# Reordered recurrent steps, and the bound on the own weight's exponent made by ScalarE

**Profiler page.** The page is one execution under the profiler, slowest core; times in us unless marked ns, Lnnn a source line. Parts: engine busy times, 40 slices in busy tenths (PEclk is TensorE's granted clock), DMA queues, the critical chain, the costliest instruction groups (busy, mean ns, idle before and its releaser), DMA issues.

```text
span 965.2 us, 11330 instructions
## 1 busy us (share of the span) xinstructions
PE 927.0 (96%) x3178; PEld 486.2 (50%) x3178; DVE 642.8 (67%) x1287; ACT 450.9 (47%) x746; POOL 102.2 (11%) x87
## 2 busy tenths in 40 slices
PE   7999999999999999998999999999999999999998
PEld 2566656666566656665444443433433433334443
DVE  3566566556655666664544486799899999755665
ACT  3433243330533333331111136688788888974221
POOL 0000000000000000000000001233242333501000
PEclk9999999999999999999999999899999999999999
DMA  9200000000000002200545330000000000042333
GB/s 354 103 1 1 1 1 4 1 1 1 0 3 0 0 0 47 44 1 1 131 137 149 111 86 0 1 1 1 0 1 0 1 0 1 1 89 51 81 83 95
DMA packets 17504, 38.19 MB, mean 40 GB/s; under 512 B 2416, under 2 KB 2672, under 8 KB 16944
## 3 DMA queue, kind: packets, MB, share of 16 engines
q1 hardware_dynamic: 17456, 37.61, 13.9%
HBM read 36.16 MB, written 1.44 MB: 39 GB/s over the span
## 4 chain that ended last, share of the span: by engine, by line
PE 77%; DVE 10%; ACT 7%; issue 5%; DMA 0%; POOL 0%; DVEq 0%; SPq 0%; ACTq 0%; POOLq 0%
PE bank L384 11%; PE bank L392 6%; PE bank L502 5%; PE bank L509 5%; PE bank L376 5%; PE bank L772 3%; PE bank L754 3%; PE bank L424 3%; PE bank L407 3%; PE bank L406 3%; PE bank L760 3%; PE bank L394 3%; PE bank L404 3%; PE bank L638 3%; PE bank L365 2%
## 5 line engine op out<-in xcount | busy, mean ns | idle before, releaser
L940 ACT ACTIVATE feat<-bank 128x512 f32<-128x512 f32 x128 | 75.7, 596 | 178.6 <-PE bank L384 178.4
L384 PE MATMUL bank<-stack,wfeat 128*128 128x512 f32 x256 | 127.5, 603 | 0.7 <-DVE stack L1468 0.7
L1474 DVE TENSOR_TENSOR scores<-bank,consts 128x384 f32<-128x384 f32 x128 | 71.1, 555 | 55.8 <-PE bank L394 53.3
L392 PE MATMUL bank<-feat 128*128 128x256 f32 x256 | 83.8, 409 | 4.7 <-DVE scores L1474 4.7
L931 ACT ACTIVATE stack<-bank 64x512 f32<-64x512 f32 x64 | 37.8, 590 | 87.8 <-PE bank L376 87.7
L1563 DVE SCALAR_TENSOR_TENSOR hh<-bank,gb 128x512 f32<-128x512 f32 x64 | 44.1, 690 | 45.3 <-PE bank L502 44.4
L638 PE MATMUL bank<-wk,wrwkv 128*128 128x512 f32 x128 | 64.1, 623 | 5.5 <-DVE wk L1738 4.1
L392 PEld LDWEIGHTS bank<-feat 128*128 128x128 f32 x256 | 40.4, 189 | 57.4 <-issue 36.8
L502 PE MATMUL bank<-nrm,wmoe 128*128 128x512 f32 (+1 forms) x128 | 65.5, 598 | 0.0
L509 PE MATMUL bank<-hh,wmoe 128*128 128x512 f32 x128 | 64.5, 594 | 0.6 <-DVE hh L1563 0.6
L1480 DVE TENSOR_SCALAR den<-bank 128x4 f32<-128x4 f32 x64 | 10.3, 162 | 81.8 <-PE bank L407 81.8
(11 more groups left out here) (185 smaller groups left out, 1740.3 us busy)
## 6 DMA issues: line engine op xcount, KB each, us to landing
gb<-gates SPq DMA_DIRECT2D x96, 256.0 KB, 4.1
wrwkv<-in_wrwkv_dram SPq DMA_DIRECT2D x1, 3328.0 KB, 19.2
wgu<-in_wgu_dram SPq DMA_DIRECT2D x1, 1088.0 KB, 21.0
x<-in_x_dram SPq DMA_DIRECT2D x4, 256.0 KB, 4.6
wmoe<-in_keys_dram SPq DMA_DIRECT2D x1, 1024.0 KB, 9.8
wmoe<-in_vals_dram SPq DMA_DIRECT2D x1, 1024.0 KB, 11.7
out_dram<-x SPq DMA_DIRECT2D x4, 256.0 KB, 6.1
wdn<-in_wdn_dram SPq DMA_DIRECT2D x1, 576.0 KB, 21.8
```

The lines of the kernel that those rows point to most:

```text
L384: pe.matmul(bank[FEAT[f % 2]][:, :], wfeat[:, h, :], stack[:, s, h, :], start=True, stop=True).then_inc(S["feat_done"], 1)
L392: pe.matmul(bank[SC][:, 0:T], fk[:, b * T:b * T + P], fq[:, b * T:(b + 1) * T], start=True, stop=True)
L940: act.activation(feat[:, p % 2, (f // 2) % 2, f % 2, :], bank[FEAT[f % 2]][:, :], ACT.Exp).then_inc(S["feat_exp"], 1)
L1474: dve.tensor_tensor(scores[:, i, :], bank[SC][:, 0:3 * P], causal, ALU.mult).then_inc(S["masked"], 1)
```

**Old kernel.**

| | before |
|---|---|
| median of 3 runs | 966.87 us (965.99 to 968.82) |
| profiled execution, its own time | 967.02 us |
| span of its profile | 965.2 us |
| PE busy | 927.0 us (96%) |
| DVE busy | 642.8 us (67%) |
| ACT busy | 450.9 us (47%) |
| POOL busy | 102.2 us (11%) |
| 720 to 760 us: PE / DVE / ACT / POOL busy | 38.46 / 36.17 / 34.06 / 14.50 of 40 us |

**Task.**

```python
def wkv(time_decay, time_first, k, v):
    w = -jnp.exp(time_decay)
    u = time_first
    ...
    def step(carry, kv):
        aa, bb, pp = carry
        kk, vv = kv
        ww = u + kk
        qq = jnp.maximum(pp, ww)
        e1 = jnp.exp(pp - qq)
        e2 = jnp.exp(ww - qq)
        out = (e1 * aa + e2 * vv) / (e1 * bb + e2)
        ww2 = pp + w
        qq2 = jnp.maximum(ww2, kk)
        e1b = jnp.exp(ww2 - qq2)
        e2b = jnp.exp(kk - qq2)
        return ((e1b * aa + e2b * vv, e1b * bb + e2b, qq2), out)
...
for l in range(L):
    h = layernorm(x, ln1_w[l], ln1_b[l])
    hh = time_shift(h)
    xk = h * tmk[l] + hh * (1 - tmk[l])
    xv = h * tmv[l] + hh * (1 - tmv[l])
    xr = h * tmr[l] + hh * (1 - tmr[l])
    k = jnp.einsum('btc,oc->bto', xk, Wk[l])
    v = jnp.einsum('btc,oc->bto', xv, Wv[l])
    sr = jax.nn.sigmoid(jnp.einsum('btc,oc->bto', xr, Wr[l]))
    rwkv = sr * wkv(time_decay[l], time_first[l], k, v)
    x = x + jnp.einsum('bto,co->btc', rwkv, Wo[l])
    h = layernorm(x, ln2_w[l], ln2_b[l])
    hh = time_shift(h)
    xk = h * cmk[l] + hh * (1 - cmk[l])
    xr = h * cmr[l] + hh * (1 - cmr[l])
    kf = jnp.square(jax.nn.relu(jnp.einsum('btc,fc->btf', xk, Wck[l])))
    kv = jnp.einsum('btf,cf->btc', kf, Wcv[l])
    x = x + jax.nn.sigmoid(jnp.einsum('btc,oc->bto', xr, Wcr[l])) * kv
```

**Change tried.** The bound on the own weight's exponent is made as Relu(EDGE - u - y) on ScalarE (`bound_own`), and `exp_own` takes exp(EDGE - that); EDGE - u is made once into `edge_less`. `bound_own` stands on ScalarE between `exp_past` and `square1`. On VectorE `own_over_past` is gone, the third mix (`mix1(..., 2)`) goes from the end of a step to behind `step_of_max` of the next, the pad of the first normalisation goes with it, and `mix2(..., 0)` is done ahead of `scan_bb`. On GpSimd `add_ffn` of item s - 3 is done at the end of step s, behind a wait for that step's `add_output` (`x_mid`), where before it was the first thing of step s + 1.

```diff
+        edge_less = sb("edge_less", [P, L])
...
-        eps, ln0_w, ln0_b, floor, floor_less, eps_sq = (vec[:, L, i:i + 1] for i in range(6))
+        eps, ln0_w, ln0_b, floor, floor_less, eps_sq, edge = (vec[:, L, i:i + 1] for i in range(7))
...
+            def bound_own(n):
+                act.wait_ge(S["y_done"], n + 1)
+                act.wait_ge(S["edge_ready"], 1)
+                if n >= 1:
+                    act.wait_ge(S["e2_done"], n)
+                act.activation(dd, yk, ACT.Relu, bias=edge_less[:, n // NG:n // NG + 1],
+                               scale=-1.0).then_inc(S["d_done"], 1)
+
             def exp_own(n):
                 act.wait_ge(S["d_done"], n + 1)
...
-                act.activation(e2, dd, ACT.Exp).then_inc(S["e2_done"], 1)
+                act.activation(e2, dd, ACT.Exp, bias=edge, scale=-1.0).then_inc(S["e2_done"], 1)
...
                 do(exp_past, s - 1)
+                do(bound_own, s - 1)
                 do(square1, s)
...
             for s in range(ITEMS):
-                do(add_ffn, s - 4)
                 do(shift2, s - 2)
                 do(state_den, s - 1)
                 do(state_num, s - 1)
+                if s >= 3:
+                    pool.wait_ge(S["x_mid"], s)
+                do(add_ffn, s - 3)
 
             A, Z = ITEMS - 2, ITEMS - 1
-            add_ffn(A - 2)
...
+            dve.tensor_scalar(edge_less[:, :], vec[:, 0:L, FIRST], -1.0, EDGE, ALU.mult,
+                              ALU.add).then_inc(S["edge_ready"], 1)
...
             def norm1(n):
                 l = n // NG
-                if n % NG == 0:
+                if n == 0:
                     pad(h1, l, LNB, "pad1_set")
...
             def key_minus_past(n):
                 dve.wait_ge(S["p_scanned"], n + 1)
+                if n >= 1:
+                    dve.wait_ge(S["d_done"], n)
...
-            def own_over_past(n):
-                l = n // NG
-                dve.wait_ge(S["y_done"], n + 1)
-                if n >= 1:
-                    dve.wait_ge(S["e2_done"], n)
-                dve.tensor_scalar(dd, yk, vec[:, l, FIRST:FIRST + 1], EDGE, ALU.add, ALU.min).then_inc(S["d_done"], 1)
...
                 if s > 2:
                     do(key_below_max, s - 1)
                     do(step_of_max, s - 1)
-                do(own_over_past, s - 1)
+                if s > 2:
+                    do(mix1, s - 1, 2)
+                if s > 2 and (s - 1) % NG == NG - 1:
+                    dve.wait_ge(S["mixed1"], 3 * s)
+                    pad(h1, s // NG, LNB, "pad1_set")
...
                 do(weigh_value, s - 1)
...
-                do(scan_bb, s - 1)
                 if s == 2:
+                    do(scan_bb, s - 1)
                     last_hidden(13)
                 do(mix2, s - 2, 0)
+                if s > 2:
+                    do(scan_bb, s - 1)
...
                 do(key_minus_past, s)
-                do(mix1, s, 2)
...
             step_of_max(Z)
-            own_over_past(Z)
+            mix1(Z, 2)
             norm2(A)
```

More of the change, by code:

```diff
@@ L85 @@
     "squared1", "var1", "logged1", "rstd1", "normed1", "diff1", "mixed1", "kv_projected", "r_done", "bias_done", "bias_taken",
-    "pad1_set", "pad2_set", "r_bounded", "r_exp", "p_scanned", "y_done", "m_done", "z_done", "d_done",
+    "pad1_set", "pad2_set", "r_bounded", "r_exp", "p_scanned", "y_done", "m_done", "z_done", "d_done", "edge_ready",
     "e3_done", "e4_done", "e2_done", "kv_done", "aa_scanned", "bb_scanned", "t2_done",
@@ L1171, in _ @@
             exp_past(Z)
+            bound_own(Z)
             square_moe1(1, LN_SIDE)
@@ L1768, in _ @@
             step_of_max(0)
-            own_over_past(0)
             last_hidden(2)
@@ L1984, in arrays_for @@
     vec[:, L, 5] = LN_EPS * LN_EPS
+    vec[:, L, 6] = EDGE
     m = lambda k: i["L1_ffn_" + k]
```

**Forecast.** The prediction took the ring of DVE, ACT and PE to bound the step. About 10 ordinary steps at 0.23 us and 3 with a pad at 0.4 us gave 3.5 us of 966.9: 963.4 us, range 960.2 to 968.0.

**After the run.** New time over old: 0.9965, so close to no change.

| | before | after |
|---|---|---|
| median | 966.92 us (965.29 to 968.88, 12 runs) | 964.81 us (959.74 to 966.91, 12 runs) |
| ratio, 95% interval | | 0.9965 (0.9951 to 0.9979) |
| profiled execution: own time, span | 967.02 us, 965.2 us | 966.91 us, 965.1 us |
| mean granted clock of that execution | 0.995 | 0.991 |
| DVE / ACT / POOL busy | 642.8 / 450.9 / 102.2 us | 638.5 / 459.3 / 93.2 us |

The account below looks back on a forecast made before the run.

Parts of the forecast that it names:

- The sign: Whole kernel: faster, at a chance of 0.50, against 0.37 for within 0.3% and 0.13 for slower.
- the net of an ordinary step: Ordinary recurrent step: 0.45 us saved at `receive` less 0.22 us for the added Relu, 0.23 us less per step.
- `receive` without its neighbour: VectorE's `receive`, 1.14 us beside GpSimd's `add_ffn`: estimated at 0.7 us alone, 0.45 us less per step.
- the ring: Recurrent steps: work handed round between DVE, ACT and PE, 16.7 us a step; only what lies on it counts.
- no engine is full: Recurrent steps: no engine is busy throughout the 16.7 us step, so only work on the ring counts.
- How many steps gain: Recurrent steps: about 10 ordinary ones gain 0.23 us each and 3 with a pad 0.4 us each.
- The Relu: ScalarE ahead of `square1`: a slot of 0.61 us, waits before two relus absorb 0.39 us, about 0.2 us reaches `receive`.
- The first ffn mix ahead of the scan: `mix2` ahead of `scan_bb`: ready 1.0 us sooner, but PE then waits for `variance1`; no gain was counted.
- The minimum taken off VectorE: `own_over_past` (0.48 us) leaves DVE ahead of `norm2`, where DVE already waits for ScalarE: brings nothing.
- The addition that moved beside the two scans: GpSimd's moved `add_ffn` falls on the scans, which have slack of 0.35 + 0.48 us behind them.
- The pads: Layer's pad, 1.23 us beside a GpSimd addition, moves to idle time before `norm2`: about 0.4 us in each of 3 steps.

**Why the prediction was right in its sum and wrong in its terms.**

The forecast was 963.4 us, 3.5 us below before, and the kernel took 964.81 us, 2.1 us below. The sign, the range and the net of an ordinary step, 0.23 us less, are as forecast. But that the net agrees is luck: it was made of three terms of which one was put at nothing and the others had the wrong size, and it was counted in more steps than have it.

All times of steps are from one `norm2` on VectorE (the second layer normalisation) to the next, in the profile of the kernel named. Three of the recurrent steps (3, 7 and 11) hold small one-column products for a layer's biases besides, three begin a layer and set its pad, and seven are ordinary.

**The main cause.** The kernel is faster because GpSimd's addition of the ffn output (`add_ffn`) no longer overlaps VectorE's `receive`, the gating that the output product waits for; that move alone brings 0.35 us a step (16.71 to 16.36 us) and took the kernel from 966.68 to 963.74 us. The rest of the change nearly cancels itself: the first mix of the second normalisation ahead of the scan brings 0.33 us a step (16.37 against 16.04 us, with the bound on VectorE), and the Relu on ScalarE costs 0.44 us a step on top of it (16.04 against 16.48 us). With everything but the Relu the kernel took 957.44 us. The terms depend on the order in which the moves are added: the Relu as the only change cost an ordinary step nothing.

| in an ordinary step | us | change |
|---|---|---|
| before | 16.71 | |
| only `add_ffn` moved | 16.36 | -0.35 |
| and the third mix and the pads moved | 16.37 | +0.01 |
| and the first ffn mix ahead of the scan | 16.04 | -0.33 |
| and the bound as a Relu on ScalarE (after) | 16.48 | +0.44 |

**`receive` without its neighbour: mechanism right, size too large.** The forecast took 0.45 us for it, and `receive` did fall from 1.14 to 0.69 us. But only 0.35 us reached the ring (the work that the engines hand on to each other round a step, and that sets its length), since the output product then had to wait for the ffn products ahead of it in TensorE's order: with only this move it started 0.28 us after `receive` ended. The step that failed was to price the operation and not to ask which other wait ends next. The forecast said that no engine is full; but in that kernel the chain of work that ends last stays on TensorE from the first ffn product (717.38 us) to the end of the second variance product (728.50 us), 11.1 of the step's 16.36 us. With the whole change this second wait is larger: `receive` ends at 723.11 us and its product starts at 723.67 us. The Trainium skill, "SBUF — State Buffer", section "Who interferes with whom", says that a VectorE instruction with two inputs in SBUF contends with a GpSimd instruction that reads SBUF, and that issue order decides which of them is held up. The trace agrees in that `receive`, which started 1.13 us behind the addition, was held up: the addition ended at 723.72 us and `receive` at 724.27 us, 0.55 us later. But the addition too was longer than without that neighbour (1.72 against 1.26 us), and GpSimd's spans are rough, so that this is no exact proof.

**How many steps gain: counted too high.** The forecast took about 10 ordinary steps and 3 with a pad. Before, `receive` took 1.14 us in only seven steps. In the three steps with biases it took 0.69 us, and steps 7 and 11 gained nothing where the clock held (17.59 us before, 17.60 us in the kernel with everything but the Relu).

**The Relu: wrong both ways.** The forecast let the waits before the two relus take up 0.39 of 0.61 us and counted 0.22 us in each step. In the order of before the Relu alone costs an ordinary step nothing (16.70 against 16.71 us): TensorE was still busy with the receptance product when ScalarE's square arrived, which hid 0.28 of the 0.61 us (`variance1`, the variance product that takes the square, came 0.33 us later), and `ffn_up`, the first ffn products, waited for their mix until the same moment as before, 3.84 us after `norm2`. In the new order the mix is early, and the Relu costs 0.44 us: the first `ffn_up` product starts 3.73 us after `norm2` with it and 3.29 us without it. A cost read off one order was carried into another.

**The first ffn mix ahead of the scan: the missing term.** The forecast said that it is ready 1.0 us sooner and that TensorE then waits for `variance1`, so that it brings nothing. With the bound on VectorE, where no Relu delays `variance1`, the same reorder brings 0.33 us a step. Beside the Relu `ffn_up` starts 0.11 us sooner than before (3.73 against 3.84 us after `norm2`). What the early mix brings a step beside the Relu stays open, for no run had the Relu and the moved `add_ffn` without it; and with the moved `add_ffn` alone a step was 0.12 us shorter (16.36 us) than with the whole change (16.48 us). The two were forecast as separate terms, while each decides what the other is worth.

**The minimum taken off VectorE: right.** It was said to bring nothing, since VectorE waits before `norm2` anyway. With the minimum put back VectorE still waited there, 0.28 us. The addition that moved beside the two scans didn't lengthen them either: they took 1.26 us together before and after.

**The pads: right in size, wrong in cause.** A step with a pad fell by 0.39 us (16.87 to 16.48 us), forecast 0.4 us for moving the pad out of the way. But with only `add_ffn` moved, and the pad left in its place at its 1.23 us, such a step took 16.48 us as well. There the addition had slowed not `receive` (0.68 us before) but `shift1`, the subtraction behind the first normalisation: 1.07 us beside it, 0.69 us without it. The pads and the third mix moved besides brought 0.11 us in such a step (16.48 to 16.37 us, with the bound on VectorE). So this term agreed by luck.

**The end of the recurrent steps: missed.** Between the last two `norm2` ScalarE works without a pause up to the second relus, so that the Relu comes through in full there: 19.69 against 18.98 us, and the same with the Relu as the only change. The 0.71 us are the Relu's slot of 0.62 us and an exponential that is 0.09 us longer. As the only change it also made the step ahead of the first biases 0.62 us longer (25.15 to 25.77 us); with the whole change that step took 25.11 us. So the profiles differ by -2.83 us in the ten steps without biases (167.67 to 164.84 us) and by +0.71 us at the end, -2.12 us in sum. That this is near the 2.1 us of the medians is no proof, since the three steps with biases changed as well: step 3 took 1.65 us less (20.62 to 18.97 us, with 6.8 us at half clock before and 3.4 us after), and steps 7 and 11 took 2.74 us more.

**The clock in the steps with biases: missed, and not settled.** In the profiled execution of after TensorE's granted clock fell to half behind the small products of steps 7 and 11, and each took 18.96 us; without the fall such a step took 17.59 us before and 17.60 us with the bound on VectorE. That is 1.37 us each, 2.7 us in that execution; besides, the clock had been at half from about 453.4 to 460.3 us, ahead of the recurrent steps, where in before it was so from about 454.4 to 457.8 us, and the first `norm2` came 1.0 us later in after. It isn't tied to the Relu: with only `add_ffn` moved, the profile shows the same two falls. With the biases of all layers ahead of the loop no step had a fall and steps 7 and 11 took 16.48 us, but the clock was at half for 10 us where the products were put, from 4 us after the first of them, and the kernel took 968.71 us. So falls come with the small products, but what decides whether one comes was not shown: in before the same products stand right behind the receptance product too, and there the clock held in steps 7 and 11. The Trainium skill, "TensorE: Matmul & The Clock Gate", section "What's actually happening", says that the clock is either 1.2 or 2.4 GHz and that the moment of its change varies between runs of the same kernel. The profiles agree with the first: stretches at half show 0.50 and the others 1.00. The runs agree with the second: the mean granted clock of after's executions went from 0.991 (966.91 us) to 1.00 (959.74 us), with the same program. These 7.2 us are more than the gain, so that one execution of either kernel can't measure it.

**What to carry to other kernels.**

Where several engines hand work round in a ring, an operation's saving is worth what is left until the next wait ends: look at what stands in the order of the consumer's engine between its operand's arrival and its start. Two changes that feed the same product (here a mix on one engine and a square on another) can't be priced one by one; ask which of the two arrives last in the new order. And before a minimum is moved to a second engine because the first looks fuller, see which of them waits in the ring: here VectorE had idle time ahead of `norm2` (0.68 us in after, 0.28 us with the minimum put back), and ScalarE, in the new order, had none up to the relus. And let each move be run alone: a size that comes out as forecast, like that of the pads here, can have another cause.

**What the runs showed of the hardware.**

- `receive`, a VectorE instruction with two SBUF inputs, took 1.14 us beside a GpSimd addition and 0.69 us without it, the subtraction `shift1` 1.07 against 0.69 us, and a pad of 2 columns 1.23 us beside a GpSimd addition and 0.17 us without one. The addition was longer too, 1.72 us beside `receive` against 1.26 us beside the scans that read PSUM; beside `shift1` it took 1.27 us.
- An exponential on ScalarE with a bias read from a tile took 0.71 us, and 0.62 us without one (128x512). The bound on ScalarE so cost the new instruction and 0.09 us in `exp_own`. The Trainium skill, "ScalarE: Activation LUTs", section "What ACT_TABLE_LOAD costs", gives about 93 ns for each such operand, and this trace agrees.
- The 28 products with a single column, gathered ahead of the loop (56 matmul records, 8.4 us), brought 10 us at half of TensorE's clock, which fell 4 us after their start; the 7 of one step (14 records, 1.6 us) were followed by a fall in some profiles and not in others.
